# A decoder layer on one core: the first stage's gap schedule reordered around the Gram products, the query products and the join

## The edit

FILL and STEPS are new lists: the Gram products (0 to 15) begin in the third gap and not in the fifth, and the inversion in the tenth and not in the twelfth. The two halves of the query products stand ahead of the join together. The scaling of queries and of Gram columns is split in one part for each Gram kind, and the keys of the first kind are scaled at the end of the period before. The normalization of keys moves into a gap. Of the four copies of the turned inverse, two go from VectorE to ScalarE, and the buffer of the turned inverse overlaps the second half of `kc` alone, so that ScalarE can fill the first half before the period ends. The prologue is changed to match.

```diff
-FILL = [(P0, KEYS), (P0 + 1, YMEAN, KEYS_R), (P0 + 2, COLS), (P0 + 3, YVAR),
-        (XMEAN, 0, 1), (2, 3, SCAN), (4, 5, 6), (7, 8, SCAN), (9, 10, XVAR),
-        (11, 12), (13, 14, 15), (), (WO,), (P0 + 4,),
-        (), (P0 + 5,), (P0 + 6, P0 + 7), (P0 + 8,), ()]
-
-STEPS = {11: 0, 12: 4, 13: 8, 14: 12, 15: 15, 16: 18, 17: 21, 18: 25}
+FILL = [(P0, P0 + 1, COLS), (YMEAN, P0 + 2, QUERIES_R), (KEYS_R, 0, 1, 2), (YVAR, COLS_R, 3, 4, 5),
+        (6, 7, P0 + 3), (XMEAN, SCAN, 8, 9), (10, 11), (12, 13), (XVAR, 14, 15),
+        (SCAN,), (WO,), (P0 + 4,), (P0 + 5,), (P0 + 6, P0 + 7),
+        (P0 + 8,), (), (NORM,), (), ()]
+
+STEPS = {9: 1, 10: 6, 11: 10, 12: 13, 13: 16, 14: 19, 15: 22, 16: 24, 17: 27}
...
-        xt_all = kc[:, :, :, :, :].rearrange("p s j c t -> p (s j c t)")[:, 0:HALF * HALF].rearrange("p (b t) -> p b t", t=HALF)
+        xt_all = kc[:, 1, :, :, :].rearrange("p j c t -> p (j c t)")[:, 0:HALF * HALF].rearrange("p (b t) -> p b t", t=HALF)
...
# TensorE
-                    proj(u, h, bank(u, 2 + g, after("a_exp", u, 2 * g + 2)), wr, g)
+                    proj(u, h, bank(u, 2 + g, free[4 + g]), wr, g)
...
-                need = {0: [after("kc_ready", u, 1), after("qrs_ready", u, 1), after("kr_ready", u, 2)],
+                need = {0: [after("kc_ready", u, 1), after("kr_ready", u, 2)],
...
-                between(0)
                 for g in range(2):
-                    bk = bank(u, g, after("t1_neg", u, 2 * g + 2), after("xt_ready", u, 2))
+                    bk = bank(u, g, after("t1_neg", u, 2 * g + 2), after("xt_odd", u, 2))
...
-                    hold(after("v_copied", u, NC), after("t2_neg", u, 2), after("xt_ready", u, 4))
+                    hold(after("v_copied", u, NC), after("t2_neg", u, 2))
...
                 if u2 is not None:
-                    s1_q(u2, h2, 0)
-                join(u1, h1, join_free, lambda g: s1_q(u2, h2, 1) if g == 0 and u2 is not None else None)
+                    for g in range(2):
+                        s1_q(u2, h2, g)
+                join(u1, h1, join_free)
...
# ScalarE
-            def s1_q(u, h, g):
-                act.wait_ge(*after("s1_full", u, 10 + g))
-                for slot in (QR_R, QR_S):
+            def s1_q(u, h, slot):
+                for g in range(2):
+                    act.wait_ge(*after("s1_full", u, 10 + g))
                     act.activation(big[h][:, slot, 2 * g:2 * g + 2, :, 1:SEG],
...
-                between()
+                for q in (0, 2):
+                    act.activation(gm[HALF * q:HALF * q + HALF, :, 0:HALF], xt_all[HALF * q:HALF * q + HALF, :, :],
+                                   ACT.Copy).then_inc(S["xt_even"], 1)
...
             def unit_period(u0, h0, b0, u1, h1, u2, h2, next_b, last_b):
-                for s in range(2):
-                    s1_inverse(u1, h1, s)
+                s1_inverse(u1, h1, 1)
...
                 if u2 is not None:
-                    for s in range(2):
-                        s1_exps(u2, h2, s)
-                    s1_q(u2, h2, 0)
+                    s1_exps(u2, h2, 0)
+                    s1_q(u2, h2, QR_S)
+                    s1_inverse(u2, h2, 0)
+                    s1_exps(u2, h2, 1)
+                    s1_q(u2, h2, QR_R)
                     s1_gated(u2, h2)
-                join(u1, h1, lambda: s1_q(u2, h2, 1) if u2 is not None else None)
+                join(u1, h1)
...
# VectorE
-                    for q in (1, 3, 0, 2):
-                        half = q % 2
-                        dve.tensor_copy(gm[32 * q:32 * q + 32, :, half * HALF:(half + 1) * HALF],
-                                        xt_all[32 * q:32 * q + 32, :, :]).then_inc(S["xt_ready"], 1)
+                    for q in (1, 3):
+                        dve.tensor_copy(gm[HALF * q:HALF * q + HALF, :, HALF:C], xt_all[HALF * q:HALF * q + HALF, :, :]
+                                        ).then_inc(S["xt_odd"], 1)
...
+                        elif i == NORM and u2 is not None:
+                            s1_kn(u2, h2)
+                        elif i == QUERIES_R:
+                            s1_queries(u1, h1, QR_R)
                         elif i == KEYS_R:
                             s1_keys_r(u1, h1)
-                        elif i == COLS:
-                            s1_cols(u1, h1)
+                        elif i in (COLS, COLS_R):
+                            s1_cols(u1, h1, int(i == COLS_R))
...
                     if at[0] in STEPS:
+                        if at[1] == 0:
+                            s1_invert(u1, h1, 0, 0)
                         s1_invert(u1, h1, at[1], STEPS[at[0]])
...
                 if u2 is not None:
-                    s1_kn(u2, h2)
-                    s1_queries(u2, h2)
+                    s1_queries(u2, h2, QR_S)
+                    s1_keys(u2, h2)
```

More of the change, by code:

```diff
@@ L40 @@
 EPS = 1e-5
-SCAN, KEYS, KEYS_R, COLS, YMEAN, YVAR, XMEAN, XVAR, WO, P0 = range(200, 210)
-FILL = [(P0, KEYS), (P0 + 1, YMEAN, KEYS_R), (P0 + 2, COLS), (P0 + 3, YVAR),
-        (XMEAN, 0, 1), (2, 3, SCAN), (4, 5, 6), (7, 8, SCAN), (9, 10, XVAR),
-        (11, 12), (13, 14, 15), (), (WO,), (P0 + 4,),
-        (), (P0 + 5,), (P0 + 6, P0 + 7), (P0 + 8,), ()]
-STEPS = {11: 0, 12: 4, 13: 8, 14: 12, 15: 15, 16: 18, 17: 21, 18: 25}
+SCAN, NORM, COLS, QUERIES_R, KEYS_R, COLS_R, YMEAN, YVAR, XMEAN, XVAR, WO = range(200, 211)
+P0 = 220
+FILL = [(P0, P0 + 1, COLS), (YMEAN, P0 + 2, QUERIES_R), (KEYS_R, 0, 1, 2), (YVAR, COLS_R, 3, 4, 5),
[3 more added lines that the diff above has]
+STEPS = {9: 1, 10: 6, 11: 10, 12: 13, 13: 16, 14: 19, 15: 22, 16: 24, 17: 27}
 KR_S, KP_S, QR_S, KR_R, QR_R = range(5)
@@ L145, in delta_stage @@
             "kr_ready": 2, "krr_ready": 1, "g_masked": 3 * NC, "kcn_ready": 2 * NC, "diag": 4 + 4 * NC, "blk_ready": 1, "x_ready": 1,
-            "xt_turned": 1, "xt_ready": 4, "t1_neg": 4,
+            "xt_turned": 1, "xt_odd": 2, "xt_even": 2, "t1_neg": 4,
             "t2_neg": 4, "v_copied": NC,
@@ L290, in s1_gram @@
                     free = free[i]
+                elif i == 9:
+                    free = free[2]
                 elif i < 10:
@@ L328, in s1_v, with join @@
                 mm.then_inc(S["v_full"], 1)
-            def join(u, h, free, between=lambda g: None):
+            def join(u, h, free):
                 gm = G[h][:, :, :, :, :].rearrange("p s c j w -> p (s c j) w")
@@ L349, in join @@
                     mm.then_inc(S["join_full"], 1)
-                between(1)
             def quads():
@@ L447, in unit_period @@
                 if u2 is not None:
-                    gram_free = [after("a_exp", u2, 6), after("a_exp", u2, 8)]
+                    free += [after("a_exp", u2, 2), after("g_masked", u1, 8)]
+                    gram_free = [after("a_exp", u2, 6), after("a_exp", u2, 4), after("a_exp", u2, 8)]
                     join_free = [after("bg_exp", u2, 8), after("n2_clamped", u2, 2)]
                 else:
-                    gram_free, join_free = free[0:2], free[2:4]
+                    gram_free, join_free = free[0:2] + [after("g_masked", u1, 8)], free[2:4]
                 def fill():
@@ L502, in _ @@
             for n in range(9):
-                s1_project(0, 0, 0, n, [(weights, 16 * NW), (weights, 16 * NW), after("a_exp", 0, 6), after("a_exp", 0, 8)])
+                s1_project(0, 0, 0, n, [(weights, 16 * NW), (weights, 16 * NW), after("a_exp", 0, 6), after("a_exp", 0, 8),
+                                        after("a_exp", 0, 2), after("a_exp", 0, 4)])
             for g in range(2):
@@ L506, in _ @@
             for i in range(4 * NC):
-                s1_gram(0, 0, i, [after("bg_exp", 0, 8), after("n2_clamped", 0, 2)])
+                s1_gram(0, 0, i, [after("bg_exp", 0, 8), after("n2_clamped", 0, 2), after("g_masked", 0, 8)])
             pe.wait_ge(*after("xv_ready", 0, 1))
@@ L512, in _ @@
                 s1_project(1, 1, 0, n, [after("g_masked", 0, 3 * NC), after("kcn_ready", 0, 2 * NC),
-                                        after("a_exp", 1, 6), after("a_exp", 1, 8)])
+                                        after("a_exp", 1, 6), after("a_exp", 1, 8),
+                                        after("a_exp", 1, 2), after("a_exp", 1, 4)])
             ln1_mean(1, after("rs1_ln", 0, 1))
             ln1_var(1)
-            s1_q(1, 1, 0)
-            join(0, 0, [after("bg_exp", 1, 8), after("n2_clamped", 1, 2)], lambda g: s1_q(1, 1, 1) if g == 0 else None)
+            for g in range(2):
+                s1_q(1, 1, g)
+            join(0, 0, [after("bg_exp", 1, 8), after("n2_clamped", 1, 2)])
             unit_period(0, 0, 0, 1, 1, 2, 0, 1, 1, None)
@@ L650, in s1_inverse @@
             def s1_inverse(u, h, s):
-                if s == 0 and (not isinstance(u, int) or u > 0):
-                    act.wait_ge(*after("xt_ready", u - 1, 4))
+                if s == 1 and (not isinstance(u, int) or u > 0):
+                    act.wait_ge(*after("xt_odd", u - 1, 2))
+                    act.wait_ge(*after("xt_even", u - 1, 2))
```

(48 more changed lines are left out.)

## The program it belongs to

```python
xn = layernorm(x)                                  # over 256 channels
q, k, v = xn @ Wq.T, xn @ Wk.T, xn @ Wv.T
alpha, aR = sigmoid(xn @ Wa.T + ba), sigmoid(xn @ WaR.T + baR)
beta, gamma = sigmoid(xn @ Wb.T + bb), sigmoid(xn @ Wg.T + bg)
def step(S, R):                                    # one token
    kn = k_t / norm(k_t)
    r = clip(v_t - S.T @ kn, -1, 1)
    S = a_t * S;  S = S + b_t * kn * (v_t - kn @ S)
    R = aR_t * R; R = R + g_t * kn * (r - kn @ R)
    o = S.T @ q_t + R.T @ q_t
x = layernorm(x + (os @ Wo.T + x))
```

## Where the time went without the edit

| | before |
|---|---|
| median of 3 runs | 4544.54 us |
| the profiled execution, its time | 4544.22 us |
| its span in the profile | 4542.5 us |
| granted TensorE clock, mean | 0.935 |
| TensorE busy, span | 3966.6 us, 87% |
| VectorE busy, span | 2703.9 us, 60% |
| ScalarE busy, span | 1735.3 us, 38% |
| in one stretch of the first stage, 1180 to 1262 us: TensorE, VectorE, ScalarE busy | 70.56, 61.83, 32.20 of 82 us |
| idle of TensorE just before the join's first products (L338), all 32 units | 98.0 us |

### One profiled run, no edit

One profiled execution on the slowest core, in us unless ns is written; L12 is line 12 of the kernel. 1 busy time (PEld: TensorE's weight loads), 2 busy tenths in 40 slices (PEclk: granted clock), 3 DMA queues, 4 the chain that ended last, 5 costly groups with the idle time before them and its releaser, 6 DMA issues. The chain is left out here.

```text
span 4542.5 us, 121318 instructions
## 1 busy us (share of the span) xinstructions
PE 3966.6 (87%) x50142; PEld 3044.9 (67%) x50142; DVE 2703.9 (60%) x6183; ACT 1735.3 (38%) x4067; POOL 415.6 (9%) x793
## 2 busy tenths in 40 slices
PE   5888888888888888888888887699999998989996
PEld 4677777777767777767777776566666666656653
DVE  4777767766776776777677676344444443212224
ACT  3433433443343343344334332255555554112224
POOL 0010001001001100100100110000000000400004
PEclk9999899999999989999999998899999999899998
DMA  1000000000000000000000000300000001411113
GB/s 64 5 9 2 9 9 2 9 9 3 9 2 9 9 2 9 9 2 9 9 2 9 7 2 7 136 20 18 18 18 16 18 18 65 165 53 45 47 45 103
DMA packets 71468, 113.93 MB, mean 25 GB/s; under 512 B 7552, under 2 KB 59392, under 8 KB 68992
## 3 DMA queue, kind: packets, MB, share of 16 engines
q1 hardware_dynamic: 64896, 90.39, 5.8%
q0 software_dynamic: 6144, 16.79, 1.2%
HBM read 67.57 MB, written 39.58 MB: 24 GB/s over the span
## 5 line engine op out<-in xcount | busy, mean ns | idle before, releaser
L1081 POOL COPY XB<-gram 32x128 f32<-32x128 f32 (+1 forms) x640 | 287.3, 449 | 2492.6 <-DVE gram L870 2337.2
L905 DVE TENSOR_TENSOR XB<-XB,tmp 128x31 f32<-128x31 f32 (+15 forms) x992 | 340.6, 343 | 34.0
L1360 ACT ACTIVATE x_sc<-x_sc,x_mx 128x256 f32<-128x256 f32 x512 | 253.7, 497 | 277.9 <-DVE x_mx L1428 277.9
L902 DVE TENSOR_TENSOR tmp<-NB,XB 128x31 f32<-128x31 f32 (+15 forms) x992 | 339.4, 342 | 30.8
L1428 DVE CUSTOM_DVE_ANT_0 x_sc<-x_ps_s,x_am 128x256 f32<-128x256 f32 x512 | 186.5, 421 | 266.5 <-PE x_ps_s L1273 266.4
L302 PE MATMUL pj<-big,kc 64*64 64x192 f32 x2048 | 209.8, 337 | 80.0 <-DVE gram L870 68.3
L407 PE MATMUL ps_out<-gram,u_sb 64*64 64x64 f32 x2048 | 253.8, 225 | 0.0
L408 PE MATMUL ps_out<-gram,w_sb 64*64 64x64 f32 x2048 | 253.6, 224 | 0.0
L405 PE MATMUL ps_out<-big,st 64*64 64x64 f32 x1536 | 231.8, 248 | 22.1 <-ACT w_sb L702 21.6
L406 PE MATMUL ps_out<-big,st 64*64 64x64 f32 x1536 | 220.6, 225 | 0.0
L302 PEld LDWEIGHTS pj<-big,kc 64*64 64x64 f32 x2048 | 147.7, 139 | 107.3 <-issue 95.6
(11 more groups left out here) (255 smaller groups left out, 9708.3 us busy)
## 6 DMA issues: line engine op xcount, KB each, us to landing
xd_scratch<-x_zeros SPq DMA_DIRECT2D x1, 9088.0 KB, 39.1
f_xtok<-xd_scratch SPq DMA_DIRECT2D x71, 128.0 KB, 2.1
yd_scratch<-f_xtok SPq DMA_DIRECT2D x71, 128.0 KB, 1.7
xin<-in_xT SPq DMA_DIRECT2D x16, 256.0 KB, 4.4
y<-in_xT SPq DMA_DIRECT2D x16, 256.0 KB, 3.0
x_scratch<-x SPq DMA_DIRECT2D x16, 256.0 KB, 3.0
x_x<-x_scratch SPq DMA_DIRECT2D x16, 256.0 KB, 3.1
x_cx<-in_ctxT SPq DMA_DIRECT2D x16, 256.0 KB, 3.1
```

The source lines that it names most:

```text
L902: dve.tensor_tensor(t, NB[:, s + 1:HALF, s:s + 1].to_broadcast([P, n, m]), XB[:, s:s + 1, 0:m].to_broadcast([P, n, m]), ALU.mult).then_inc ...
L905: dve.tensor_tensor(XB[:, s + 1:HALF, 0:m], XB[:, s + 1:HALF, 0:m], t, ALU.subtract).then_inc(inv, 1)
L1081: pool.tensor_copy(dv[rows, s, cs, :, :], G[h][rows, s, cs, :, half * HALF:half * HALF + HALF]).then_inc(S["diag"], 1)
L1360: act.activation(sc[:, h % SB, qt, :], sc[:, h % SB, qt, :], ACT.Exp, scale=-1.0, bias=mx[:, h % SB, qt:qt + 1], accum_out=sums[:, h % SB, ...
```

## A guess before measuring

No engine was taken as full throughout the first stage: TensorE's order bounds it up to the masks, then VectorE until the inverse. Up to -1.5 us a period, times 31, about -45 us, gave 4500 us, range 4420 to 4585.

## Measured

Change in run time: +5.3%.

The changed kernel took 4782.61 us (median of 4 runs, 4780.6 to 4784.62), 1.0534 times the time before (95% interval 1.0521 to 1.0547; before 4543.39 us with the runs beside it): 239 us slower, outside the range that was forecast and on the other side.

The account below looks back on a forecast made before the run.

Parts of the forecast that it names:

- Step 1: Up to the inverse: earlier inversion against five more Gram groups and added VectorE work, inverse -1 to +2 us.
- Step 2: At the join: query products fill 2 us of its wait; tail falls from 10.5 to about 8 us.
- Step 3: At the first projections of a period: less slow clock, a gain of 1 us.
- The rival: Last chunk lacks filler, third residual comes late: TensorE idles 5 us, +2 us a period, about 4605 us; chance of slower 0.28.

## Review

### Why the prediction was wrong

The forecast was 4500 us and faster, from a gain of 1.5 us in each of 31 periods; measured were 239 us of loss, 7.6 us a period.

**The main cause is the new order of the gaps.** With the two gap lists of before and everything else as changed, the kernel took 4566.95 us: 216 of the 239 us are gone. With only the start of the inversion put back behind the third chunk's residual it took 4683.74 us, 99 us less. The new lists with the old end of the period still cost about 140 us (4681.12 against 4541.10). The mechanism is in the trace: VectorE works in the order of its program, and in the third chunk the residual that product w needs stood behind a scan (2.32 us), a transpose of 1.93 us with what belongs to it, and six steps of the inversion. TensorE idled 4.59 us before product w in each of 30 periods, then ran w in 1.12 instead of 0.68 us. In the last chunk, which has no projections left between its products, it idled another 2.28 us before pred.

**Step 1, the inverse comes about as early as before, -1 to +2 us: missed by 1 us.** The five groups of Gram products put ahead of the third chunk's rhs (what VectorE makes for the chunk's product u) cost 4.7 us there, not the net 3 that was worked out: from the start of the recurrence to that rhs it is 36.9 us before and 41.6 after, in the mean of the periods between 900 and 1450 us. The 5.5 us of products were priced well, as TensorE's busy time in that stretch rose by 5.2 us (33.7 to 38.9). The term that missed is the 2.5 us of stalls that they were to fill: its idle time fell by half a microsecond only (3.2 to 2.7). From that rhs to the inverse it is 40.4 us before and 38.9 after: the earlier start of the inversion gave 1.6 us and not the 3 that 8 us less 5 us of added work should leave. In sum the inverse came 3.1 us later in its period.

**Step 2, the tail of the period, from the inverse to the next recurrence, shrinks from 10.5 to about 8 us: this step failed most.** It is 14.2 and 16.1 us in turn. The step looked at when the inverse is ready and took it for granted that TensorE would be there waiting. TensorE was the late one: the third chunk's wait, the last chunk's wait of 2.28 us for the copy of u and the slow clock behind both brought it to the join 4.4 us after the inverse. The query products then filled no wait, because there was none. Behind the join's first products came 2.93 us of waiting for ScalarE, whose second set of exponentials and all copies of queries now stand ahead of its part of the join and start only when TensorE has made the queries. So from the join's first product to the next recurrence it is 10.7 us and not less than the 10.1 of before, although half of the query products had left that stretch. That ScalarE copies the turned inverse at about VectorE's price, 1.5 us on the path, was also short: 2.13 us for two copies, where four took VectorE 2.83 us. In those periods the tail grew by 4.9 us (mean 15.1 against 10.2) and the inverse came 3.1 us later: 8.0 us, where the stage's mean is 7.6.

In one arrangement the step's idea held in part. With the old gap lists and the new end of the period the join's wait for the inverse fell from 98.0 to 61.7 us in all, and the tail was 9.7 us against 10.2, not 8. But the inverse came 1.1 us later, and the products ran slower: TensorE idled 9.8 us less in the stage, and the same products took 32.8 us more. "TensorE idles less" came true there, "and keeps its clock" did not.

**Step 3, less slow clock, 1 us a period: the opposite came.** The stage's granted clock fell from 0.92 to 0.87, and the same 42880 products took 105 us more. A period now has three slow stretches (0.66, 0.50 and 0.63) behind waits of 4.59, 2.28 and 2.93 us. The Trainium skill, "TensorE: Matmul & The Clock Gate", section "HAM oscillation — how this bites in real kernels", describes a kernel that waits in every tile and so starts each one at the half rate; the trace here agrees, with waits for VectorE and ScalarE in the place of a DMA. The slower products are 44% of the loss, 3.4 us a period, where the sum had a gain of 1 us. The forecast had also read the clock from one join, in which the first products took 3.63 us; only 8 of the 32 joins before were that slow, and the other 24 took 2.2 to 2.8 us, so there was less slow clock to win.

**The rival was named, and underpriced.** The prediction's own other side was that the last chunk has no filler left and that the third residual stands behind scan, transposes and six steps, for 5 us of idle; 4.59 us were measured. It was left out of the sum, as an alternative to it, though the program puts the residual in that place in every period. It was given 2 us a period, without the slow products behind it, and even its 4605 us lay outside the range that was stated.

**The end of the period is the second cause, and the two are not separate.** With only the end of the period put back as it was (half of the query products between the two rounds of the join, ScalarE's old order, all four copies of the turned inverse on VectorE), the kernel took 4681.12 us, 101 us less. With the gap lists of before, that same new end costs only 26 us (4566.95 against 4541.10). Of the 241 us that the two cost together, about 140 come from the lists alone, 26 from the end alone, and 75 only when both are there. With the old lists TensorE is at the join first and waits for the inverse (61.7 us in all), and most of ScalarE's longer run lies in that wait; with the new lists TensorE comes late, ScalarE's run starts late with it, and the join's second products wait 88.6 us.

In the same way the end of the period and the start of the inversion put back together gave 132 us and not the 200 of the two apart. Of the idle time nearly all came back, 120 of 127 us, although the join waited for the inverse again; of the slow products, 9 of 73 us. So what is missing is in the clock. Why it stayed low in that run is open.

Open is also what the early Gram products cost by themselves, as they were not tried alone. With them, but with the inversion begun behind the third chunk's residual and the key and gate projections back in the last chunk, the kernel took 4634.86 us, 68 us more than with both lists back; it idled 87 us more, 60.3 of them where ks waits for the state, behind the inversion's transposes.

Moving work away from a wait moved the wait more than once. With the gate projection one gap later, pred no longer waited for u, but w waited as long for its residual, and the kernel took 4833.65 us, 51 more.

### What to carry to other kernels

In a schedule where several engines walk one list of gaps, check every piece put into a gap against what stands behind it on the same engine: a piece that is longer than the other engine's filler in that gap stops the dependent chain, in every period. The program order and the durations in the trace of before show this ahead of any run. Forecast when both sides arrive at a meeting point, not only the one that is late today. Price an idle stretch of TensorE with the slow products behind it: here the clock was worth 105 us beside 134 us of idle time. Do not count on the clock to come back with the idle time: with the end of the period and the start of the inversion both put back, 120 us of waiting went and only 9 us of slow products. And before one row stands for a period, look at the same row in the others.

### What the runs showed of the hardware

The clock also fell behind short waits where TensorE had been partly idle just before: around a wait of 2.28 us it went to 0.84 and then 0.50, and 8 products of 128x256 took 1.98 us there against 1.09 at full clock. The longer wait of 4.59 us was followed by a shorter slow stretch, 0.66 over the next 5 us and full clock from 1232 us on.

ScalarE took 1.06 us for one 32x1024 copy (2.13 us for two) and VectorE 0.71 us (2.83 us for four), so the copy cost 1.5 times as much on ScalarE. The Trainium skill, "Trainium Architecture — The Big Picture", section "The five engines, in one table", has VectorE up to about three times faster per element in simple arithmetic; the factor of 1.5 that this copy shows lies within that.
